# Attention scores computed twice, the second time transposed with mask and maximum added by TensorE

## What was changed

Scores are computed as before, now with the mask added by a matmul into the same PSUM region, and only for their maximum per query and head. The maximum is split into a high and a low part, transposed once on PE and copied back; a matmul then writes minus the maximum into PSUM, and a second score product, with K as the stationary operand, adds the transposed scores to it. Exp reads that PSUM and writes P transposed (keys on partitions) straight to the operand of P times V; mask and scale of the sequence are the bias and scale of exp. The scaling and masking pass, the subtraction, the P transposes and the copies of P go. K is copied once instead of four times with head masks; Q is copied twice, with even and odd heads. V of all four tiles is computed and copied together. Half of the low parts of the gated activations move from DVE to POOL.

```diff
-            def p_transposed(g, t):
...
             def scores(g, t):
...
+                else:
+                    pe.wait_ge(exp_done, n)
+                for b in range(BT):
+                    for r in range(ROWS):
+                        s = r * R + BT * n + b
+                        pe.matmul(ps_a[:, r, b * P:(b + 1) * P], ident_r[row_tile(r), s:s + 1].broadcast_to([R, P]),
+                                  mask_row[row_tile(r), :].unsqueeze(1).broadcast_to([R, CK, SEQ]),
+                                  start=(b == 0), stop=False)
+                for c in range(CK):
+                    for b in range(BT):
+                        for r in range(ROWS):
                             at = slice(t * P + b * SEQ, t * P + (b + 1) * SEQ)
-                            last = pe.matmul(ps_s[b * SEQ:(b + 1) * SEQ, r, c * QUAD * SEQ:(c + 1) * QUAD * SEQ],
-                                             q_t[rows_, c, at], k_by_head[rows_, c, :, at], start=True, stop=True)
+                            last = pe.matmul(ps_a[:, r, b * P + c * SEQ:b * P + (c + 1) * SEQ],
+                                             q_eo[row_tile(r), c, BT * t + b].rearrange("p h q -> p (h q)"),
+                                             k_t[row_tile(r), c, at], start=False,
+                                             stop=(c == CK - 1 and b == BT - 1))
+                last.then_inc(s_done, 1)
+
+            def max_transposed(g, t):
+                pe.wait_ge(max_split, TILES * g + t + 1)
+                pe.transpose(ps_max, m_hl[:].bitcast(F32).rearrange("p r i -> p (r i)"), ident[:]).then_inc(maxt_done, 1)
+
+            def scores_t(g, t):
+
+                pe.wait_ge(maxt_copied, TILES * g + t + 1)
+                for c in range(CK):
+                    for r in range(ROWS):
+                        pe.matmul(ps_a[:, r, 2 * P + c * P:2 * P + (c + 1) * P],
+                                  sel[row_tile(r), c].rearrange("p b k -> p (b k)"), m_t[row_tile(r), :],
+                                  start=(c == 0), stop=False)
+                for c in range(CK):
+                    for b in range(BT):
+                        for r in range(ROWS):
+                            at = slice(t * P + b * SEQ, t * P + (b + 1) * SEQ)
+                            last = pe.matmul(ps_a[b * SEQ:(b + 1) * SEQ, r, 2 * P + c * P:2 * P + (c + 1) * P],
+                                             k_t[row_tile(r), c, at],
+                                             q_eo[row_tile(r), c, BT * t + b].rearrange("p h q -> p (h q)"),
+                                             start=False, stop=(c == CK - 1))
+                last.then_inc(st_done, 1)
+
+            def p_times_v(g, t):
...
+                for hp in range(2):
+                    for r in range(ROWS):
+                        for b in range(BT):
+                            seq = slice(b * SEQ, (b + 1) * SEQ)
+                            pe.matmul(ps_c[row_tile(r), b, P:2 * P],
+                                      ones_m[seq, 2 * hp:2 * hp + 2, :].rearrange("p h d -> p (h d)"),
+                                      p_t[seq, n % 2, r, :, hp, :], start=(hp == 0), stop=(hp == 1))
+                for c in range(CK):
+                    for hp in range(2):
+                        for r in range(ROWS):
+                            for b in range(BT):
+                                seq = slice(b * SEQ, (b + 1) * SEQ)
+                                last = pe.matmul(ps_c[row_tile(r), b, c * SEQ:(c + 1) * SEQ],
+                                                 v_m[seq, t, c * ROWS + r, 2 * hp:2 * hp + 2, :]
+                                                 .rearrange("p h d -> p (h d)"),
+                                                 p_t[seq, n % 2, r, c, hp, :], start=(hp == 0), stop=(hp == 1))
...
             def stage_x(g, m, more):
                 for t in range(TILES):
-                    if t < TILES - 1:
-                        mlp_gate(m, 2 * t)
-                    p_transposed(g, t)
+                    mlp_gate(m, 2 * t)
+                    max_transposed(g, t)
                     mlp_up(m, 2 * t)
+                    scores_t(g, t)
+                    if t > 0:
+                        projection(g, t - 1)
                     mlp_gate(m, 2 * t + 1)
+                    mlp_up(m, 2 * t + 1)
+                    if t + 1 < TILES:
+                        scores(g, t + 1)
+                    elif more:
+                        x_transposed(g + 1)
                     p_times_v(g, t)
...
@@ def _(act):
+            def max_copy(g, t):
+                act.wait_ge(maxt_done, TILES * g + t + 1)
+                act.activation(m_t[:], ps_max, ACT.Copy).then_inc(maxt_copied, 1)
+
+            def exps(g, t):
...
+                act.activation(p_t[:, n % 2].rearrange("p r c h q -> p r (c h q)"), ps_a[:, :, 2 * P:4 * P], ACT.Exp,
+                               bias=exp_tab[:, 0, n:n + 1], scale=exp_tab[:, 1, n:n + 1]).then_inc(exp_done, 1)
...
@@ def _(pool):
-            def subtract_max(g, t):
...
@@ def _(dve):
-            def scores_masked(g, t):
...
+            def scores_max(g, t):
...
+                dve.tensor_reduce(s_max[:], ps_a[:, :, 0:2 * P].rearrange("p r (a k) -> p r a k", k=SEQ), AX_X, ALU.max)\
+                    .then_inc(max_done, 1)
+                dve.wait_ge(max_done, n + 1)
+                dve.tensor_copy(m_hl[:, :, 0:BT * CK], s_max[:]).then_inc(max_hi, 1)
+                dve.wait_ge(max_hi, n + 1)
+                dve.tensor_tensor(m_hl[:, :, BT * CK:2 * BT * CK], s_max[:], m_hl[:, :, 0:BT * CK].bitcast(F32),
+                                  ALU.subtract).then_inc(max_split, 1)
```

More of the change, by code:

```diff
@@ L27 @@
 PAIRS = HEADS // 2
-QUAD = 4
+ROWS = 4
+R = P // ROWS
 SCALE = float(D) ** -0.5
@@ L102, in block_kernel @@
         h2_lo = sb("h2_lo", [P, CK, GTOK], F32R)
[L103 to L111, removed]
+        q_eo = sb("q_eo", [P, CK, BG, 2, SEQ])
+        k_t = sb("k_t", [P, CK, GTOK])
+        s_max = sb("s_max", [P, ROWS, BT * CK])
+        m_hl = sb("m_hl", [P, ROWS, R], F32R)
+        m_t = sb("m_t", [P, P], F32R)
+        p_t = sb("p_t", [P, 2, ROWS, CK, 2, SEQ])
+        v_m = sb("v_m", [P, TILES, PAIRS, 4, D])
+        ones_m = sb("ones_m", [P, 4, D])
+        sum_inv = sb("sum_inv", [P, BT, CK, SEQ])
         o_t = sb("o_t", [P, CK, P])
@@ L218, in _ @@
             sp.dma_start(proj_b[:], rows[0:1, :].broadcast_to([P, C])).then_inc(rows_loaded, 16)
-            for b in range(BT):
-                src = mask.rearrange("(n b) k -> b n k", b=BT)[b:b + 1].broadcast_to([SEQ, NT, SEQ])
-                sp.dma_start(mask_raw[b * SEQ:(b + 1) * SEQ], src).then_inc(mask_loaded, 16)
+            for r in range(ROWS):
+                sp.dma_start(mask_raw[row_tile(r), :], mask).then_inc(mask_loaded, 16)
             sp.dma_start(mlp_b2[:], rows[1:2, :].broadcast_to([P, C])).then_inc(y_free, 16)
@@ L293, in q_proj @@
             def q_proj(g):
+                pe.wait_ge(h1_scaled, CK * g + CK)
+                if g == 1:
+                    pe.wait_ge(exp_done, TILES)
                 for c in range(CK):
[L295 to L312, removed]
+                    product(ps_a[:, c, :], wqk, h1, slice(c * P, (c + 1) * P), slice(0, GTOK), CK).then_inc(q_done, 1)
@@ L314, in scores, with v_proj @@
+            def v_proj(g, tiles):
+                for t in tiles:
+                    if is0(g):
+                        pe.wait_ge(ps_m_read, 1)
+                    else:
+                        pe.wait_ge(k_copied, CK * g + t // 2 + 1)
+                    product(v_bank(g, t), h1, wv, slice(t * P, (t + 1) * P), slice(0, C), CK).then_inc(v_done, 1)
             def scores(g, t):
                 n = TILES * g + t
-                pe.wait_ge(q_copied, CK * g + CK)
-                pe.wait_ge(k_copied, QUAD * (CK * g + CK))
@@ L340, in p_transposed @@
[L340 to L351, removed]
-                    pe.wait_ge(h2_scaled, CK * g)
[L353 to L362, removed]
-                    pe.wait_ge(x1_done, n)
-                for c in range(CK):
[L365 to L370, removed]
@@ L460, in stage_x @@
-                    if t + 2 < TILES:
-                        v_proj(g, t + 2)
-                    if t + 2 < TILES:
-                        scores(g, t + 2)
-                    if t == 2:
-                        mlp_gate(m, 6)
-                    if more and t == 3:
-                        x_transposed(g + 1)
-                    if t == 3:
-                        mlp_down(m, 0, range(early(more)))
-                    projection(g, t)
+                    mlp_up(m, 2 * t + 1)
[3 more added lines that the diff above has]
+                        x_transposed(g + 1)
@@ L498, in first_group @@
+                    if t == 3:
+                        k_proj(1, (1,))
+                    if t + 1 < TILES:
+                        scores(0, t + 1)
+                    p_times_v(0, t)
                 q_proj(1)
```

(240 more changed lines are left out.)

247 lines of the change are left out of this document (97 added, 150 removed).

## The computation

```python
def _attention(x, attention_mask, qkv_w, proj_w, proj_b):
    ...
    attn = jnp.einsum('bhnd,bhmd->bhnm', q, k) * HEAD_DIM ** (-0.5)
    mask = attention_mask[:, None, None, :]
    attn = jnp.where(mask == 0, -jnp.inf, attn)
    all_inf = jnp.all(attn == -jnp.inf, axis=-1, keepdims=True)
    attn = jnp.where(all_inf, 0.0, attn)
    p = jax.nn.softmax(attn, axis=-1)
    out = jnp.einsum('bhnm,bhmd->bhnd', p, v).transpose(0, 2, 1, 3).reshape(B, N, C)
    return out @ proj_w.T + proj_b
...
x = x + _attention(_adaln(x, c, ...), attention_mask, ...)
x = x + _mlp(_adaln(x, c, ...), ...)
```

## Baseline

| | |
|---|---|
| time, median of 2 runs | 305.39 us (303.6 to 307.18) |
| profiled execution: its time / its span | 304.71 / 302.9 us |
| PE busy | 271.2 us (90%), 2338 matmuls |
| PEld busy | 221.2 us (73%) |
| DVE busy | 218.4 us (72%) |
| ACT busy | 171.0 us (56%) |
| POOL busy | 99.7 us (33%) |
| L802 POOL subtraction of the maximum, x15 | 28.9 us, mean 1929 ns |
| L634 ACT exp, x16 | 18.3 us, mean 1144 ns |
| L607 ACT masked K copies, x32 | 19.1 us, mean 700 ns |
| L988 DVE scale and mask, x32 | 22.5 us, mean 743 ns |
| mean granted PE clock | 0.972 |

### One profiled run, no edit

How to read it: one execution, slowest core, us unless ns; L and a number is a source line. 1 busy time by engine, 2 the same in 40 slices (tenths; PEclk the granted TensorE clock), 3 DMA queues, 4 the chain that set the end, 5 groups by cost and what they waited for, 6 DMA issues and landing times. The chain is left out here.

```text
span 302.9 us, 5877 instructions
## 1 busy us (share of the span) xinstructions
PE 271.2 (90%) x2338; PEld 221.2 (73%) x2338; DVE 218.4 (72%) x303; ACT 171.0 (56%) x355; POOL 99.7 (33%) x94
## 2 busy tenths in 40 slices
PE   7857886496599989999899899989899999999996
PEld 7744666384387767887687677969678778988885
DVE  2894878954949898854768997954598986646653
ACT  4569366466437586565347767482565774244440
POOL 2680283810542372240325153230605532040000
PEclk9799979979869999999999999999999999999999
DMA  6952031200020000010300000010000000100002
GB/s 254 152 189 71 2 88 55 69 2 0 0 69 2 2 1 2 1 38 0 100 6 2 0 2 3 0 35 19 18 2 2 0 2 0 42 30 3 0 0 70
DMA packets 8539, 10.11 MB, mean 33 GB/s; under 512 B 2880, under 2 KB 7232, under 8 KB 8512
## 3 DMA queue, kind: packets, MB, share of 16 engines
q1 hardware_dynamic: 8224, 9.19, 10.6%
q10 hardware_dynamic: 288, 0.56, 0.5%
HBM read 7.65 MB, written 2.10 MB: 32 GB/s over the span
## 5 line engine op out<-in xcount | busy, mean ns | idle before, releaser
L251 PE MATMUL ps_m<-h_hi,w_hi 128*128 128x512 f32 x112 | 49.2, 439 | 2.4 <-DVE h_lo L957 2.4
L802 POOL TENSOR_TENSOR s_sb<-s_sb,s_max 128x1024 f32<-128x1024 f32 x15 | 28.9, 1929 | 55.7 <-DVE s_max L996 55.7
L251 PE MATMUL ps_m<-h_lo,w_hi 128*128 128x512 f32 x112 | 44.9, 401 | 0.0
L251 PE MATMUL ps_m<-h_hi,w_lo 128*128 128x512 f32 x112 | 44.9, 401 | 0.0
L822 POOL TENSOR_TENSOR g_lo<-gate,g_hi 128x512 fp32r<-128x512 f32 x12 | 15.5, 1292 | 63.2 <-ACT g_hi L673 63.2
L673 ACT ACTIVATE g_hi<-gate 128x512 fp32r<-128x512 f32 x32 | 20.2, 630 | 27.1 <-DVE gate L1055 27.1
L1012 DVE RECIPROCAL sum_inv<-ps_c 128x256 f32<-128x256 f32 x16 | 28.0, 1750 | 6.3 <-PE ps_c L357 6.3
L1055 DVE SCALAR_TENSOR_TENSOR gate<-w_raw,gate 128x512 f32<-128x512 f32 x32 | 31.3, 977 | 1.0
L666 ACT ACTIVATE w_raw<-ps_m,half_b 128x512 f32<-128x512 f32 x28 | 19.2, 686 | 22.6 <-PE ps_m L251 22.4
L988 DVE SCALAR_TENSOR_TENSOR s_sb<-ps_s,score_mul,mask_add 128x512 f32<-128x512 f32 x32 | 22.5, 743 | 9.8 <-PE ps_s L325 9.8
L634 ACT ACTIVATE s_sb<-s_sb,exp_shift 128x1024 f32<-128x1024 f32 x16 | 18.3, 1144 | 18.2 <-POOL s_sb L802 16.9
(11 more groups left out here) (121 smaller groups left out, 649.5 us busy)
## 6 DMA issues: line engine op xcount, KB each, us to landing
w_raw<-weights SPq DMA_DIRECT2D x7, 512.0 KB, 3.6
x_in<-x SPq DMA_DIRECT2D x4, 512.0 KB, 3.8
out<-y SPq DMA_DIRECT2D x16, 128.0 KB, 1.7
s_sb<-mod_w ACTq DMA_DIRECT2D x1, 512.0 KB, 5.1
s_sb<-mask SPq DMA_DIRECT2D x2, 256.0 KB, 8.5
w_raw<-weights SPq DMA_DIRECT2D x1, 256.0 KB, 6.0
w_pr<-proj_w SPq DMA_DIRECT2D x1, 256.0 KB, 4.5
proj_b<-rows SPq DMA_DIRECT2D x1, 128.0 KB, 7.1
```

Of the source, the lines that this page charges most:

```text
L251: last = pe.matmul(dst, lhs[a][:, k, lhs_at], rhs[b][:, k, rhs_at], start=(k == 0 and (a, b) == PARTS[0]), stop=(k == n - 1 and (a, b) == ...
L802: pool.tensor_tensor(s_v, s_v, s_max[:, t % 2, :].unsqueeze(2).broadcast_to([P, HEADS, SEQ]), ALU.subtract).then_inc(max_subtracted, 1)
```

## A guess before measuring

The prediction took TensorE to set the end from the second group on: added work of +2 us over 16 tiles, less 10 of 15.5 us of waits, net -8 us, giving 297 us, range 281 to 315.

## Timing with the edit

The changed kernel takes 323.8 us (median of 11 runs, 322.7 to 329.6) against 305.1 us (10 runs, 301.9 to 307.6): ratio 1.066, 95% interval 1.062 to 1.069, slower. The profiled execution has a span of 321.0 us, 18.1 us more than before.

The account below looks back on a forecast made before the run.

Parts of the forecast that it names:

- From the second group on TensorE sets the end: Kernel before, second group on: waits around 220 to 228 us are TensorE's own work; idle mostly in first 80 us.
- Waits pay for it: TensorE's waits for exps, masked K copies and placed V go or shorten; 10 of 15.5 us counted, net -8 us.
- 15.5 us of old waits: TensorE waits before: 8.3 us for exps behind the POOL subtraction, 5.2 for masked K copies, 2.0 for placed V.
- The added work: TensorE attention steps per tile: 3.05 us in place of 2.93 us, +2 us over 16 tiles.
- The sums and P times V: Per tile on TensorE: 96 short records at the old 14 ns each, 1.35 us.
- The straight scores: First score product per tile: half the old columns streamed through four tiles side by side, about 0.5 us.
- the transposed ones: Second score product per tile, giving transposed scores: the same columns streamed through eight tiles, about 0.5 us.
- the mask and maximum rows: Matmuls per tile adding the mask and minus the maximum in PSUM: an estimated 0.15 us each.
- The rival named: 32-row tiles overlap only in pairs: score products 2.6 us instead of 1.3, 21 us more, 318 us; slower had chance 0.20.

## Review

### Why the prediction was wrong

The forecast was 297 us, range 281 to 315; the kernel took 323.8 us against 305.1. The main cause of the 18.7 us is two new waits of TensorE in groups 1 to 3, 13.1 us, with a slower clock behind three of the five standstills that cost an estimated 4.7 us more. Both come from where the instructions were put in the engines' lists, not from what the change computes. With the clamp of the next norm (0.16 us) ahead of one reciprocal on VectorE and the last gated product of a group (0.68 us) ahead of another, and nothing else changed, the kernel took 306.3 us instead of 323.8, a ratio of 1.007 (1.003 to 1.011) to the kernel before.

Point by point:

- **"From the second group on TensorE sets the end"** was right for the kernel before (busy for 177.6 of 184.0 us there), but not for groups 1 to 3 of the changed kernel as it was, where TensorE stood idle for 13.8 of 201.9 us. With these two instructions moved it holds again: 182.8 of 184.2 us.
- **"Waits pay for it" is the step that failed.** It counted 10 us of 15.5 us of old waits (the exp behind the subtraction, the K copies, the placed V) as saved, net 8 us with the added work. The old waits did leave groups 1 to 3, where they were 5.8 us (1.9 + 1.9 + 2.0). But it only took waits away: it did not place the new steps in the lists, and so put new waits at nothing. The copy of the transposed maximum stood on ScalarE behind four norm products that wait for VectorE: two waits of 3.0 us. The reciprocal now waited for P times V as the last step of a tile, and held back the last gated product, on which the down product hangs: three waits of 2.3 us.
- **Group 0 gave nothing.** Of the 15.5 us of old waits 9.7 lay there, so at least 4 of the 10 us were expected there. The first MLP product starts at 82.25 us, and did at 82.03 us. The new chain of group 0 ends in a standstill of 5.2 us before that product, longer than the old one of 2.4 us. The granted clock up to that product was also lower, 0.84 against 0.93, and the change drops the matmuls that kept TensorE busy in waits there. Neither a shorter chain nor the dropped matmuls put back was tried, so the share of each stays open.
- **The added work was mis-sized.** The forecast said that TensorE's attention steps of a tile take 3.05 us in place of 2.93 us, 0.12 us more; measured, with the slower first full product after them (0.20 us) counted on both sides, 3.85 for 3.13, 0.72 us more. The sums and P times V came out as forecast (1.29 for 1.35 us), and so did the transposed maximum (0.11). The straight scores took 0.89 us instead of 0.5, the transposed ones 0.62 instead of 0.5, the mask and maximum rows 0.37 each instead of 0.15. The forecast counted streamed columns. The straight product has 32 records with 128 weight columns and 64 streamed ones; with the streamed columns halved it still took 0.86 us, so streaming does not set it. That the weight loads do is argued, not shown. The Trainium skill, "TensorE: Matmul & The Clock Gate", section "LDWEIGHTS (loading the stationary operand)", says that a load takes the number of columns over 1.2 in ns, whatever the number of rows: an estimate of 107 ns for 128 columns, or 27 ns a record with four row groups side by side. The trace's spacing agrees: 0.89/32 = 28 ns a record. A load record itself is longer, but its growth fits too: 106, 132 and 187 ns for 32, 64 and 128 weight columns (P times V, transposed and straight scores), about 0.84 ns a column on top of some 80 ns.
- **The rival named** (32-row tiles that overlap only in pairs, score products of 2.6 us, 318 us) came near the time by luck, for another reason. The score products with their rows took 2.25 us, not 1.3, and in groups 1 to 3 that added work did use up what the old waits gave: with the two new waits gone TensorE was idle 5.0 us less than before and busy 5.2 us more, and so the kernel ends level with before and not at 297 us. With the mask and maximum rows left out besides, it took 299.5 us. But the loss itself was not this: with the added work in place and the two waits gone, the kernel was 1.6 us over the kernel before as it ran then (304.7 us).

### What to carry to other kernels

A change that adds a step to a chain across engines has to be placed in each engine's list: for each new instruction, ask what stands ahead of it there and what that waits for. Here two instructions of 0.16 and 0.68 us in the wrong place cost 17.5 us, and the profile showed both as waits of TensorE with the engine before them idle. One of the two had stood in the right place before the change; compare each engine's list before and after, not only what was added. When a product is cut into small tiles, do not price it by its streamed columns alone: count the weight columns that are loaded too, and the change from full products to small tiles and back (here 0.16 and 0.20 us).

### What the runs showed of the hardware that was not expected

The clock after a standstill. Stretches of the changed kernel behind the two waits in group 1, which ended at 121.39 and 134.96 us, and around the one that ended at 206.44 us in group 2 (length, busy us of TensorE, weight loads, VectorE, ScalarE and GpSimd, granted clock, DMA share, GB/s):

```profile
121.30:125.20 3.90, 3.81 (x46) 2.96 (x47) 0.83 (x2) 3.20 (x6) 1.27 (x1) 0.56 0.02 4
135.80:139.00 3.20, 3.20 (x15) 2.82 (x14) 1.68 (x4) 1.42 (x4) 0.39 (x1) 0.57 0.00 0
204.00:206.90 2.90, 0.58 (x5) 0.46 (x4) 2.90 (x6) 1.03 (x2) 1.26 (x1) 0.99 0.00 0
206.90:210.20 3.30, 3.30 (x14) 2.93 (x13) 1.95 (x5) 1.68 (x4) 0.27 (x1) 0.50 0.02 5
210.20:214.00 3.80, 3.80 (x26) 3.49 (x26) 1.26 (x4) 0.72 (x2) 3.53 (x5) 1.00 0.18 62
```

After a wait of 2.3 us TensorE ran for 3.3 us at a granted clock of 0.50, the 1.2 GHz level, which costs another 1.65 us. The three low stretches together cost an estimated 4.7 us (length times the missing share of the clock), most of the 5.2 us of busy time that went with the two moves. It is not so after each wait: behind the one of 3.0 us that ended at 194.44 us the clock stayed at 1.00 up to 204 us, though the same wait in group 1 was followed by 0.56, and behind the one of 2.3 us in group 3, which ended at 273.54 us, it was 1.00 too. What decides it is not shown.

Small tiles issue fast: the 64 records of P times V, on tiles of 64 rows by 32 columns, took 0.69 us, 11 ns each.
